# Statistics of x moved to VectorE, with more buffers, earlier loads and paced w_down sums

## The diff under test

The statistics of x are no longer two activations per quarter on ScalarE (Identity and Square with accumulation, after a copy of the first column) but one bn_stats per quarter and one bn_aggr per four quarters on VectorE; ScalarE only starts the loads, two quarters ahead of use, at a group's head. The final arithmetic on sums becomes copies of mean and variance. The quarters are spread a little differently over groups. Own tokens of block 1 get four places, and then a seventh buffer, where they had two. The loads of the ternary units are issued before the stores of a group and wait for the unit's absolute value, not its finish. GpSimd's wait for VectorE's products (f_hc) is dropped for the last loads of gate/up. In the key/value/query stage there are two buffers for the mean row, and five rope tables where there were three. GpSimd's load of piece j of w_down waits until 5j/4 pieces of x have had their mean subtracted. The rest of the diff declares semaphores.

```diff
@@ -50,7 +50,7 @@
         _e += 3
-    _k = 2 if GROUPS[_n][1] == 0 else 3
+    _k = 3 if GROUPS[_n][1:3] == (1, 1) or _n < 13 else 2
     while _k and _x < NX:
@@ -70,7 +70,7 @@
-XBS = [0, 1, 2, 3, 4, 5, 0, 1] + [0, 1] * 4
+XBS = [0, 1, 2, 3, 4, 5, 0, 1, 2, 3, 0, 1, 6, 0, 1, 6]
 XBN = [XBS[:_i + 1].count(XBS[_i]) for _i in range(16)]
@@ -198,19 +198,16 @@
         XH = [at(f"XH{i}", 180224 + 2048 * i, [128, 512], F32) for i in range(2)]
-        S1 = at("S1", 207872, [128, 256], F32)
-        S2 = at("S2", 208896, [128, 256], F32)
-        CP = at("CP", 209920, [128, 64], F32)
+        MVX = at("MVX", 207872, [128, 64, 2], F32)
+        BSX = [at(f"BSX{i}", 208384 + 96 * i, [128, 24], F32) for i in range(2)]
         RV = at("RV", 210176, [128, 64], F32)
...
         EVO = at("EVO", 210816, [128, 16], F32)
-        T1 = at("T1", 205824, [128, 64], F32)
-        T2 = at("T2", 206080, [128, 64], F32)
         T3 = at("T3", 206336, [128, 64], F32)
...
         MT = at("MT", 206976, [128, 96], F32)
-        XB = [at(f"XB{i}", 57344 + (32768, 40960, 0, 8192, 16384, 24576)[i], [128, 2048], F32) for i in range(6)]
+        XB = [at(f"XB{i}", (90112, 98304, 57344, 65536, 73728, 81920, 195584)[i], [128, 2048], F32) for i in range(7)]
         XN = [at(f"XN{i}", 57344 + 49152 + 4096 * i, [128, 2048], BF16) for i in range(2)]
@@ -222,13 +219,13 @@
         sqs = at("sqs", 126976, [128, 512], BF16)
-        TB = [at(f"TB{i}", 128000 + 768 * i, [128, 192], F32) for i in range(3)]
+        TB = [at(f"TB{i}", (128000, 128768, 129536, 194816, 206848)[i], [128, 192], F32) for i in range(5)]
         R2 = at("R2", 146688, [128, 512], F32)
...
         WD = [at(f"WD{i}", 173312 + 7168 * i, [128, 7, 512], BF16) for i in range(3)]
-        MB = at("MB", 203776, [128, 512], F32)
+        MB = [at(f"MB{i}", (203776, 207616)[i], [128, 512], F32) for i in range(2)]
         ssq = [at(f"ssq{i}", 209920 + 32 * i, [128, 4], F32) for i in range(2)]
@@ -393,11 +390,13 @@
+                    if u + 3 < NU:
+                        e.wait_ge(f_ab, u + 1)
+                        if u >= 3:
+                            e.wait_ge(f_ts[u % 3], 16 * (u // 3))
+                        sp_elem(e, u + 3)
+                for u in ELEMS[n]:
                     e.wait_ge(f_tn, u + 1)
-                    if u >= 3:
-                        e.wait_ge(f_ts[u % 3], 16 * (u // 3))
-                    if u + 3 < NU:
-                        sp_elem(e, u + 3)
                     e.dma_start(scr_wt[:, u % 16, 512 * (u // 16):512 * (u // 16 + 1)],
@@ -407,6 +406,7 @@
                 if n == 5:
+                    e.wait_ge(n_xn, 16)
                     for u in range(3):
@@ -428,7 +428,8 @@
                     e.wait_ge(x_ms, 16 * 12)
-                    e.dma_start(MB[:], mean_row(0)).then_inc(k_mb, 16)
+                    e.dma_start(MB[0][:], mean_row(0)).then_inc(k_mb[0], 16)
+                    e.dma_start(MB[1][:], mean_row(1)).then_inc(k_mb[1], 16)
                 if NG - 4 <= n < NG - 2:
@@ -456,29 +457,32 @@
             e.wait_ge(f_sil, NG // 2)
-            for j in range(3):
+            e.wait_ge(f_hc, NG // 2)
+            for j in range(5):
                 e.dma_start(TB[j][:], rope_k[128 * j:128 * (j + 1), :]).then_inc(k_tb[j], 16)
-            e.wait_ge(f_hc, NG // 2)
             sp_piece(e, 4)
-            e.wait_ge(k_xs, 4)
-            e.dma_start(MB[:], mean_row(1)).then_inc(k_mb, 16)
             sp_piece(e, 5)
...
                 if i % 4 == 0 and i // 4 + 2 < 20:
-                    e.wait_ge(k_mc, i // 4 + 1)
-                    e.dma_start(MB[:], mean_row(i // 4 + 2)).then_inc(k_mb, 16)
+
+                    b = i // 4 + 2
+                    if b == 2:
+                        e.wait_ge(k_xs, 4)
+                    else:
+                        e.wait_ge(k_mc, b - 2)
+                    e.dma_start(MB[b % 2][:], mean_row(b)).then_inc(k_mb[b % 2], 16)
                 if i in (8, 12, 16, 20):
...
                 t = i - 1
-                if t >= 0 and t + 3 < 80:
-
-                    e.wait_ge(k_t2, ropes_upto(t + 1))
-                    tn = t + 3
+                if i >= 2 and i + 3 < 80:
+
+                    e.wait_ge(k_t2, ropes_upto(i - 1))
+                    tn = i + 3
                     src = rope_k[128 * tn:128 * (tn + 1), :] if tn < 64 else rope_q[128 * (tn - 64):128 * (tn - 63), :]
-                    e.dma_start(TB[tn % 3][:], src).then_inc(k_tb[tn % 3], 16)
+                    e.dma_start(TB[tn % 5][:], src).then_inc(k_tb[tn % 5], 16)
                 if 4 <= t <= 64 and t % 4 == 0:
@@ -600,7 +604,7 @@
                             e.wait_ge(f_tn, sum(len(x) for x in ELEMS[:n]))
-                        if sum(x[1] for x in GROUPS[:n]):
+                        if l - 1 < NL - 6 and sum(x[1] for x in GROUPS[:n]):
                             e.wait_ge(f_hc, sum(x[1] for x in GROUPS[:n]))
@@ -630,6 +634,9 @@
                     pair, dq = j // 2, j % 2
+
+                    if j >= 4:
+                        e.wait_ge(k_xs, 5 * j // 4)
                     if j >= 3:
@@ -747,33 +754,36 @@
+        def dve_quarter(v, u):
+
+            t, c = u // 4, u % 4
+            v.wait_ge(x_l[u % 2], 16 * (u // 2 + 1))
+            if c == 0 and t >= 2:
+                v.wait_ge(x_c, t - 1)
+            v.bn_stats(BSX[t % 2][:, 6 * c:6 * c + 6], XH[u % 2][:]).then_inc(x_s, 1)
+            if c == 3:
+                v.wait_ge(x_s, u + 1)
+                v.bn_aggr(MVX[:, t], BSX[t % 2][:]).then_inc(x_c, 1)
+
         def dve_fin(v):
-            v.wait_ge(x_s, NX)
-            v.tensor_reduce(T1[:], S1[:].rearrange("p (t c) -> p t c", c=4), axis=AXX, op=ALU.add)
-            v.tensor_reduce(T2[:], S2[:].rearrange("p (t c) -> p t c", c=4), axis=AXX, op=ALU.add)
-            v.drain()
-            v.tensor_scalar(MN[:, 0:64], T1[:], 1.0 / 2048.0, None, ALU.mult)
+            v.wait_ge(x_c, NX // 4)
+            v.tensor_copy(MN[:, 0:64], MVX[:, :, 0])
+            v.tensor_copy(T3[:], MVX[:, :, 1])
             v.tensor_copy(MN[:, 64:80], MVO[:, :, 0])
...
             v.transpose(MT[:], MN[:]).then_inc(x_mt, 1)
-            v.tensor_tensor(T1[:], MN[:, 0:64], CP[:], ALU.subtract)
-            v.drain()
-            v.tensor_tensor(T1[:], T1[:], T1[:], ALU.mult)
-            v.drain()
-            v.scalar_tensor_tensor(T3[:], T2[:], 1.0 / 2048.0, T1[:], ALU.mult, ALU.subtract)
-            v.drain()
             v.tensor_scalar(EV[:], T3[:], EPS_LN, EPS_RMS, ALU.add, ALU.mult).then_inc(x_v, 1)
...
             v.wait_ge(k_x[PXS[i]], 16 * (PXN[i] + 1))
-            mb = MB[:]
+            mb = MB[0][:]
             if b == 0:
-                v.wait_ge(k_mb, 16)
+                v.wait_ge(k_mb[0], 16)
             else:
@@ -802,6 +812,8 @@
                 t1, t2 = 2 * pair, 2 * pair + 1
+                for u in QTRS[n][0:1]:
+                    dve_quarter(v, u)
                 v.wait_ge(f_m, 7 * n + 2)
@@ -817,6 +829,8 @@
                     dve_elem(v, u)
+                for u in QTRS[n][1:2]:
+                    dve_quarter(v, u)
                 if n == FIN:
@@ -835,6 +849,8 @@
                     dve_elem(v, u)
+                for u in QTRS[n][2:]:
+                    dve_quarter(v, u)
                 v.wait_ge(f_m, 7 * n + 6)
@@ -1042,22 +1058,11 @@
-        def act_quarter(s, u):
-
-            t = u // 4
-            x = XH[u % 2]
-            if u >= 1:
-                s.wait_ge(x_s, u)
-            if u + 1 < NX:
-                act_qload(s, u + 1)
-            s.wait_ge(x_l[u % 2], 16 * (u // 2 + 1))
-            if u % 4 == 0:
-                s.activation(CP[:, t:t + 1], x[:, 0:1], AF.Copy).then_inc(x_c, 1)
-                s.wait_ge(x_c, u + t + 1)
-            s.activation(x[:], x[:], AF.Identity, accum_out=S1[:, u:u + 1]).then_inc(x_c, 1)
-            s.wait_ge(x_c, u + t + 2)
-            s.activation(x[:], x[:], AF.Square, bias=CP[:, t:t + 1], scale=-1.0,
-                         accum_out=S2[:, u:u + 1]).then_inc(x_s, 1)
+        def act_qnext(s, u):
+
+            if u + 2 < NX:
+                s.wait_ge(x_s, u + 1)
+                act_qload(s, u + 2)
@@ -1087,6 +1092,7 @@
             act_qload(s, 0)
+            act_qload(s, 1)
             for n in range(NG):
@@ -1104,15 +1110,14 @@
                     act_turned(s, 7 + 2 * n)
-                for u in QTRS[n][0:1]:
-                    act_quarter(s, u)
+                if n >= 1:
+                    for u in QTRS[n - 1][1:] + QTRS[n][0:1]:
+                        act_qnext(s, u)
                 for u in PREP[n]:
...
                         act_scale(s, n, u)
-                    for u in QTRS[n][1:]:
-                        act_quarter(s, u)
                 if n == FIN + 1:
@@ -1166,10 +1169,10 @@
-            s.wait_ge(k_mb, 16 * (b + 1))
+            s.wait_ge(k_mb[b % 2], 16 * (b // 2 + 1))
             if b >= 3:
                 s.wait_ge(k_xs, 4 * (b - 1))
```

(12 more changed lines are left out.)

## What the kernel has to compute

```python
xn = layernorm(x)                                   # mean and variance over 2048
qkv = xn @ ternary(w_qkv).T                         # 16 query heads, 4 key/value heads, 128 each
q, k = rope(rms_norm(q)) * q_gain, rope(rms_norm(k))
y = softmax(causal(q k^T / sqrt(128))) v            # 8192 tokens
s = rms_norm(y) @ ternary(w_proj).T
gate = silu((xn @ w_gate) * s_gate)                 # int8 weights, 2048 -> 8192
up   = (xn @ w_up) * s_up
g = silu(((gate * up) @ w_down) * s_down)           # 8192 -> 2048
out = x + s * g
```

## The kernel as it stood

| what | before |
|---|---|
| median of 3 runs | 4790.13 us |
| profiled execution, its own time | 4780.02 us |
| span of its slowest core (core 0) | 4778.6 us |
| spans of the 8 cores | 4708.3 to 4778.6 us |
| busy PE / DVE / ACT / POOL | 91% / 72% / 54% / 33% |
| mean granted TensorE clock, core 0 | 0.969 |
| idle of PE before L1327 (a group's first products), put down to POOL's sums (L615) | 18.1 us in 3 waits |
| ACT waits for quarters of x (L1057 and L1055), 400 to 1400 us | 138.4 and 94.6 us |
| chain that ended last: PE / DVE / DMA | 54% / 16% / 14% |

### Profiler output for the unedited kernel

The page is one execution under the profiler, slowest core; times in us unless marked ns, Lnnn a source line. Parts: engine busy times, 40 slices in busy tenths (PEclk is TensorE's granted clock), DMA queues, the critical chain, the costliest instruction groups (busy, mean ns, idle before and its releaser), DMA issues.

```text
span 4778.6 us, 73941 instructions; the slowest of 8 cores (4708.3 to 4778.6 us)
## 1 busy us (share of the span) xinstructions
PE 4346.9 (91%) x20512; PEld 1971.2 (41%) x20512; DVE 3434.2 (72%) x4775; ACT 2565.1 (54%) x4863; POOL 1560.7 (33%) x1415
## 2 busy tenths in 40 slices
PE   3789888889889998878988989999999999999899
PEld 2334333334334443334443444444444444444344
DVE  4667666667667765546679877888887788888855
ACT  4455554545545511323344567767776777677632
POOL 2443333434434444666674011021103101210032
PEclk8899999999999999989999999999999999999999
DMA  5455565655555424999995133354334333433485
GB/s 170 131 160 150 163 166 156 165 155 154 162 155 159 150 81 147 317 319 327 331 334 194 54 133 115 113 163 135 133 128 163 116 110 115 145 132 122 157 256 205
DMA packets 404250, 805.55 MB, mean 169 GB/s; under 512 B 30096, under 2 KB 290192, under 8 KB 370576
## 3 DMA queue, kind: packets, MB, share of 16 engines
q1 hardware_dynamic: 325392, 513.47, 32.9%
q0 software_dynamic: 41600, 220.23, 15.4%
q10 hardware_dynamic: 36864, 67.13, 5.1%
HBM read 562.64 MB, written 226.53 MB: 165 GB/s over the span
## 4 chain that ended last, share of the span: by engine, by line
PE 54%; DVE 16%; DMA 14%; issue 6%; ACT 3%; SPq 3%; DVEq 2%; POOL 2%; ACTq 0%; POOLq 0%
PE ps L1428 12%; PE ps L1450 7%; PE ps L1489 7%; PE ps L1534 5%; DMA MB<-scr_mn 4%; PE ps L1327 3%; PE ps L1332 3%; PE ps L1381 3%; PE ps L1350 3%; PE ps L1366 3%; DMA scr_h<-HX 2%; PE ps L1361 2%; PE ps L1355 2%; PE ps L1408 2%; DVE DN L968 2%
## 5 line engine op out<-in xcount | busy, mean ns | idle before, releaser
L1246 ACT ACTIVATE P<-ps,nshift 128x1024 bf16<-128x1024 f32 x960 | 1060.8, 1112 | 402.5 <-PE ps L1489 351.7
L954 DVE TENSOR_TENSOR DN<-DN,P 128x1024 f32<-128x1024 f32 x840 | 1029.0, 1225 | 202.4 <-ACT P L1246 163.6
L1428 PE MATMUL ps<-BC,HC 128*128 128x512 bf16 x3584 | 950.3, 380 | 17.6 <-DMA HC<-scr_h 17.5
L685 POOL TENSOR_TENSOR P<-P,mask 128x128 bf16<-128x128 bf16 x256 | 140.1, 570 | 1539.0 <-ACT P L1250 1404.3
L1489 PE MATMUL ps<-QB,KT 128*128 128x512 bf16 x1920 | 573.3, 380 | 12.0 <-DMA QB<-scr_q 8.7
L1450 PE MATMUL ps<-P,VT 128*128 128x512 bf16 x1920 | 571.9, 380 | 1.1 <-DVE YO L940 1.1
L1428 PEld LDWEIGHTS ps<-BC,HC 128*128 128x128 bf16 x3584 | 347.9, 98 | 427.5 <-issue 25.8
L611 POOL TENSOR_TENSOR WX<-W 128x1024 bf16<-128x1024 bf16 x70 | 148.2, 2117 | 500.1 <-DVE WTB L748 379.2
L1327 PE MATMUL ps<-A,W 128*128 128x512 bf16 x1024 | 253.3, 392 | 50.3 <-DVE ps L851 26.3
L1361 PE MATMUL ps<-A,W 128*128 128x512 bf16 x1024 | 248.5, 387 | 50.9 <-ACT S L1098 50.9
L1366 PE MATMUL ps<-A,W 128*128 128x512 bf16 x1024 | 246.0, 384 | 43.2 <-DVE U L807 43.2
(11 more groups left out here) (199 smaller groups left out, 7481.0 us busy)
## 6 DMA issues: line engine op xcount, KB each, us to landing
BC<-scr_wd SPq DMA_DIRECT2D x112, 1024.0 KB, 6.7
PX<-xt SPq DMA_DIRECT2D x80, 1024.0 KB, 16.4
XH<-xb ACTq DMA_DIRECT2D x256, 256.0 KB, 3.8
scr_wd<-WD POOLq DMA_DIRECT2D x64, 896.0 KB, 11.0
HC<-scr_h SPq DMA_DIRECT2D x56, 1024.0 KB, 12.1
scr_h<-HX SPq DMA_DIRECT2D x64, 640.0 KB, 4.4
W<-w_gate POOLq DMA_DIRECT2D x35, 1024.0 KB, 5.6
W<-w_up POOLq DMA_DIRECT2D x35, 1024.0 KB, 5.5
```

Source lines behind the costliest of these rows:

```text
L954: v.tensor_tensor(dn[:], dn[:], P[j % 6][:], ALU.add).then_inc(v_acc, 1)
L1246: s.activation(P[j % 6][:], wide, AF.Exp, bias=bias).then_inc(a_exp, 1)
L1428: op = t.matmul(bank(6 + gi % 2), HC[ch % 5][:, k % 8, 128 * ts:128 * (ts + 1)], BC[cw % 5][:, k % 8, :], start=(k == 0), stop=(k == 31))
```

## Forecast, written ahead of the run

TensorE was taken to set the time, waiting for others in both touched stages. The terms -30 -10 -20 -5 +25 -40 summed to -80 us, about 4710 us, range 4655 to 4785.

## On the chip

New time over old: 1.0139, so slower.

The changed kernel takes 4847.27 us (4841.5 to 4854.17, 4 runs) against 4786.2 us for the kernel before in the same measurement: a ratio of 1.0139, 95% interval 1.0117 to 1.0162, so it is slower by 1.4%, 61 us.

A forecast was written before the change was run, and what follows sets the result against it.

The forecast's parts named there:

- 25 us for VectorE's U: Gate/up stage: 25 us added to TensorE's wait for VectorE's U, as 256 bn_stats add 173 us to VectorE.
- a heavier pinch: Gate/up: VectorE rises to about 175 of 200 us busy, tighter after groups that carry units and products.
- ScalarE's stalls go, 30 us and 10 us: Gate/up: freed ScalarE saves about 30 of 51.8 us waiting for units' absolute values, 10 of 50.9 us for S3.
- A late load will now hold VectorE: Gate/up: late loads of x stop VectorE instead of ScalarE, so only 10 us of the S3 wait go.
- 20 us at the start from more places: Gate/up start: more places for block 1's tokens save 20 us of the 50.3 us wait for normalized tokens.
- 5 us at GpSimd's last sums: Gate/up: the looser wait before GpSimd's last weight sums saves 5 us.
- 40 us in key/value: K/V stage: pacing moves some 14 MB out, 45 us less; second mean place and five rope tables let TensorE use 40.
- The later pieces fall in the query part, which has room: Query part: w_down pieces delayed by pacing land here; it is bound by VectorE and has DMA room.
- the way to the other side: Gate/up: VectorE becomes the limit, its 173 us nearly whole against about 150 us given back, near 4815 us; slower: 0.08.

## Afterwards

### Why the prediction was wrong

It forecast 4710 us and a gain of 80 us; the kernel took 4847.27 us and lost 1.4%. The main cause is the 256 bn_stats on VectorE. Where a pair (the four groups on one pair of weight blocks) ends, VectorE works without a pause, and each bn_stats there pushes back U, its first sum of the next group, for which TensorE's sixth product waits. The short waits for U (under 6 us each) went from 43.2 to 111.3 us, and the eight matmuls behind a wait from 384 to 434 ns each. With only the statistics put back on ScalarE, gate/up ended at 1850 us instead of 1941 us, and one execution took 4766.85 us; with bn_stats cut to 8 columns, and all loads and waits kept, the time was 0.9958 of the time before.

- **25 us for VectorE's U: this is the step that failed.** The forecast took 30 and 10 us off for a freed ScalarE and added 25 us for U, a gain of 15 us. Between the 9th and the 121st of the 128 groups, where the statistics run, the kernel lost 76 us (1529.1 to 1605.0 us on the mean of the cores), and with the statistics back on ScalarE it took 1513.4 us: the move cost 92 us. The forecast had counted VectorE's busy time, 150.55 us of 200, and expected about 175; it measured 165.46, and less only because fewer groups ran in that stretch. The time went into a backlog that the mean hides. In one pair VectorE came to its last combination at 893.98 us and to the next group's U only at 900.75 us, while TensorE had stood ready since 897.63 us; four bn_stats in the busy stretch before it had cost 2.79 us. On the two traced cores TensorE's idle time in gate/up rose by 35 us and its busy time by 20 us, together the 55 us between the ends of the stage (1903 and 1958 us). How much is place and how much is sum was measured with the loads of x left out: the same 256 bn_stats spread 3, 3, 3, 0 over the four groups instead of 2, 2, 2, 3 lowered the time from 1.012 to 1.0015 of the kernel before and the end of gate/up from 1922 to 1875 us; at 8 columns, with the loads, it was 1849 us. The forecast named a heavier pinch there and had one sum of 25 us for all of it.
- **ScalarE's stalls go, 30 us and 10 us: right for the first, misread for the second.** The wait for the units' absolute values fell by 42.1 us, some of it into waits for U at the same places (5.79 us near 344 us and 7.08 us near 1233 us). The wait for the copy S3, 50.9 us in four long stalls, was taken to stand behind ScalarE's loads of x, with 10 us to gain. None of it went: the four stalls are there in every trace, in the changed kernel under U's name with 62.3 us, and without the loads of x with 53.0 us. ScalarE did wait 17.73 us for a quarter of x at the first of them, but VectorE waited at the same moment 12.32 us for its store of HX, and from 480 to 494 us the DMA engines were 0.90 busy. Why transfers are late at these four places no run shows.
- **A late load will now hold VectorE: right, but small.** VectorE waited 80.4 us for quarters; without any of these loads the kernel still took 1.012 of the time before.
- **20 us at the start from more places: nearly right in size, at another wait.** TensorE's wait for normalized tokens was 50.3 us and is 51.1 us. The wait for VectorE's combination of an earlier group beside it fell from 26.3 to 8.1 us, and the 9th group began 16 us earlier on the mean of the cores. That this came from the places alone was not tried.
- **5 us at GpSimd's last sums: failed.** The 18.1 us of waits are gone, but in their place TensorE waits for U: 5.30, 5.29 and 11.23 us. GpSimd, which no longer waits for VectorE's products there, makes ten sums in a row from 1910.52 us, and a subtraction of VectorE that reads the mean from SBUF, 2.29 us a group earlier, lasts until they are through. In the kernel before, GpSimd waited 9.33 us between such sums, and the first two subtractions took 3.12 and 4.70 us. In the kernel after:

```profile
1915.34 18.14 DVE L792 TENSOR_TENSOR XT0a<-PX,MB 128x2048 bf16<-128x2048 f32 x1
1941.33 3.57 PE L1369 MATMUL ps<-A,W 128*128 128x512 bf16 x8 [11.23 <-DVE U L819]
```

The last eight groups took 122.5 us before and 124.2 us after, on the mean of the cores.

- **40 us in key/value: failed.** The forecast divided GpSimd's 351.31 us by five sums of 1.15 us, took 61 pieces of w_down to run there, and meant to push ten of them out by pacing. The busy time also held 53 loads and 53 stores of 0.53 and 0.58 us. The groups of GpSimd in the kernel before, 1930 to 2460 us, and after, 1958 to 2520 us:

```profile
L640 POOL TENSOR_TENSOR WD<-WD 128x512 bf16<-128x512 bf16 x53 | 60.9, 1149 | 76.7 <-DMA WD<-w_down 76.5
...
L646 POOL DMA_DIRECT2D scr_wd<-WD x53 | 30.9, 583 | 31.5 <-POOL WD L644 26.8 <-DMA scr_wd<-WD 2.8 <-issue 1.9
```

```profile
L647 POOL TENSOR_TENSOR WD<-WD 128x512 bf16<-128x512 bf16 x53 | 61.0, 1150 | 87.6 <-DMA WD<-w_down 87.4
```

53 pieces ran there before and 53 after: the pacing allows what happened anyway, so it took hardly any bytes away. The DMA engines stayed full (1.00, 318 GB/s), and the stage stayed at 551 us. That the second mean row and the five rope tables could not help while these engines were full is an inference; neither was tried alone.

- **The later pieces fall in the query part, which has room: the room was of the wrong kind.** The queries took 290 us instead of 277, and 276 again with the pacing of GpSimd's sums taken out. The timeline of the kernel after shows a product of 128x4 numbers, 0.15 us by itself, spanning four of GpSimd's five sums:

```profile
2601.41 1.17 POOL L647 TENSOR_TENSOR WD<-WD 128x512 bf16<-128x512 bf16 x1
...
2602.44 4.57 DVE L905 TENSOR_TENSOR krg<-kr,gain 128x4 f32<-128x4 f32 x1
2602.53 1.15 POOL L648 TENSOR_TENSOR WD<-WD 128x512 bf16<-128x512 bf16 x1
...
2605.85 1.14 POOL L651 TENSOR_TENSOR WD<-WD 128x512 bf16<-128x512 bf16 x1
2607.22 0.69 DVE L911 TENSOR_TENSOR KRO<-ps,krg 128x512 bf16<-128x512 f32 x1 [0.21 <-issue]
...
2608.17 0.58 PE L1302 MATMUL ps<-ident,KRO 128*128 128x128 bf16 x4 [4.68 <-DVE KRO L911]
2608.55 3.62 PE L1411 MATMUL ps<-WQ,XT1a 128*128 128x512 bf16 x8
```

TensorE waits 4.68 us for it and then runs eight matmuls in 3.62 us. The Trainium skill, page "SBUF — State Buffer", section "SBUF: two separate sides", says that VectorE and GpSimd share one pair of SBUF ports under an exclusive lock, which a VectorE instruction with two SBUF inputs and a GpSimd one that reads SBUF contend for, and which whichever starts first holds for its whole instruction. The trace agrees that VectorE was held, 4.57 us against 0.15, but over four GpSimd instructions and not one. That such meetings make up the whole 13 us is an inference: the one product went only from 39.3 to 44.3 us in this part. With the pacing the last piece was loaded at 2698.4 us, before at 2533.3 us; that taking the pacing out returns the part to 276 us was measured.

The forecast also named the way to the other side: VectorE's 173 us show nearly whole against 150 us given back, near 4815 us. Its direction was right. About 92 us of VectorE's work showed, and the kernel ended later still, because of what was to be given back only the start and the units' waits were.

### What to carry to other kernels

Before work is moved to an engine in order, lay its list beside the moment at which the critical engine wants each result, for the heaviest group of a period: VectorE at 83% of its time made TensorE's short waits grow by 68 us, because four bn_stats of 0.69 us stood in the busy stretch ahead of the one operation that was waited for. Place such work in groups with slack, and check that the loads then still come early enough; with three, three, three and no bn_stats in a pair's groups and the loads kept, the kernel grew to some 4885 us. A wait that vanishes from a table may have changed its name: compare the long ones by their time, one by one. And count pieces by the number of instructions in the groups, not by dividing a busy time.

### What was not expected of the hardware

- A VectorE operation on 128x4 numbers in SBUF took 4.57 us beside GpSimd's sums, 0.15 us otherwise. A subtraction that reads the mean from SBUF did so too: one of two in the kernel after took 18.1 us beside ten such sums, against 2.28 us with the mean in PSUM, and the same one took 18.1 to 18.2 us in the traces of four of the kernels above:

```profile
L792 DVE TENSOR_TENSOR XT0a<-PX,ps x18: 2277/2279/2289, 2000.3 to 2619.4; 128x2048 bf16<-128x2048 f32 x18
L792 DVE TENSOR_TENSOR XT0a<-PX,MB x2: 2286/10214/18143, 1904.9 to 1915.3; 128x2048 bf16<-128x2048 f32 x2
```

- bn_stats on an SBUF tile kept its 680 to 698 ns through the whole stage, with GpSimd's sums beside it.
- After a wait of only 3.95 us TensorE was granted 0.50 of its clock, and the eight matmuls behind it took 3.57 us instead of 1.89 us. In the kernel without loads and with the spread 3, 3, 3, 0 a wait of 2.76 us was enough (0.52 from 699.2 to 702.6 us, and 3.43 us for the eight). Behind the waits of 1.37 us in the kernel before the eight took 1.89 us.
